# Attention normalizers as two f16 products of halves, and four row buffers for the expert gathers

### What does this kernel compute?

```python
xn = layernorm(x)
# graph: W is filled by scatter-add from 41,250 (dst, src, weight) entries
g = xn @ W.T + bias
# linear attention
q, k, v = split(xn @ W_qkv)
q = relu(rmsnorm(q, qn_w)); k = relu(rmsnorm(k, kn_w))        # 16 heads of 64
kv = einsum('hnd,hne->hde', k, v)
o = einsum('hnd,hde->hne', q, kv)
o = o / (einsum('hnd,hd->hn', q, k.sum(n)) + 1e-6)
x = x + g + o @ W_out + b_out
# experts, top 2 of 8, hidden size 256
t = rmsnorm(layernorm(x)) * norm_scale
y = sum over the two chosen e of prob_e * (swiglu(t @ w1[e] + b1[e]) @ w2[e] + b2[e])
x = x + layernorm(x) + y
```

### Which lines change?

The normalizer's product takes its queries as two f16 halves with an f16 mask, into the same bank. ScalarE makes the high half (`query_hi`) and GpSimd the low one (`query_lo`), each two units ahead, in two buffers. The queries are scaled down by 2^-10 through the query weights so that they fit f16, and the epsilon with them. The gathers get four row buffers, index tiles and semaphores in place of two, and the loops over blocks go by four.

```diff
 FOLD = SX / (SQ * SKV)
+SD = 2.0 ** -10
 EPS_LN, EPS_Q, EPS_T = 1e-5, 1e-6, 1e-5
...
         ks_sum = S([PAIRS]); ks_inv = S([PAIRS])
-        ln_st = S([2, 12]); ln_mv = S([2, 2]); ln_sd = S([2, 1]); ln_rs = S([2, 1]); tiny = S([8]); row_st = S([2, 8])
+        ln_st = S([2, 12]); ln_mv = S([2, 2]); ln_sd = S([2, 1]); ln_rs = S([2, 1]); tiny = S([8]); row_st = S([2, 8]); q_lo_odd = S([AW], F16)
         table_at = S.at
...
         kvt = tail([2, PAIRS * P], F16)
-        head_mask = tail([P])
+        head_mask = tail([P], F16)
         after_q = tail.at
...
         quarter_part = [tail([2, QUARTER], F16)]
+        q_hi = [tail([AW], F16) for _ in range(2)]; q_lo = [tail([AW], F16)]
+        q_lo.append(q_lo_odd)
         w_acc = view(C_AT, [WINDOWS * P])
...
         T2 = Place(table_at, TOP)
-        rows = [T2([D]) for _ in range(2)]
-        row_idx = [T2([1], I32) for _ in range(2)]
+        rows = [T2([D]) for _ in range(4)]
+        row_idx = [T2([1], I32) for _ in range(4)]
         rowT = [T2([2, KT, P], F16) for _ in range(2)]
...
         eps_mm = sem("eps_mm"); eps_ready = sem("eps_ready")
-        at_mm = sem("at_mm"); at_f = sem("at_f"); at_hi = sem("at_hi"); at_done = sem("at_done")
+        at_mm = sem("at_mm"); den_hi = sem("den_hi"); den_lo = sem("den_lo"); at_f = sem("at_f"); at_hi = sem("at_hi"); at_done = sem("at_done")
         acc_hi = sem("acc_hi"); acc_lo = sem("acc_lo")
...
         w_slot_in = sem("w_slot_in"); expert_ready = sem("expert_ready")
-        row_in = [sem(f"row_in{h}") for h in range(2)]; idx_ready = sem("idx_ready")
+        row_in = [sem(f"row_in{h}") for h in range(4)]; idx_ready = sem("idx_ready")
         rt_psum = sem("rt_psum"); rt_hi = sem("rt_hi"); rt_done = sem("rt_done")
...
             pool.memset(zeros, 0.0).then_inc(consts, 1)
-            for tile_, v in ((eps_x, EPS_LN / (SX * SX)), (eps_k, EPS_Q * 65536.0), (eps_den, 64e-12 * EPS_Q),
+            for tile_, v in ((eps_x, EPS_LN / (SX * SX)), (eps_k, EPS_Q * 65536.0), (eps_den, 64e-12 * EPS_Q * SD * SD),
                              (eps_b, EPS_LN), (eps_t, EPS_T / (ST * ST))):
...
+            def query_lo(unit):
+                g, j = divmod(unit, PAIRS)
+                pool.wait_ge(den_hi, unit + 1)
+                pool.tensor_tensor(q_lo[unit % 2], ut[:, j, g * AW:(g + 1) * AW], q_hi[unit % 2], ALU.subtract).then_inc(den_lo, 1)
+
             def attend_lo(j, g, unit):
+                if unit == 0:
+                    for early in range(2):
+                        query_lo(early)
+                if unit + 2 < AT_UNITS:
+                    query_lo(unit + 2)
                 pool.wait_ge(at_hi, unit + 1)
...
                                         compute_op=ALU.add).then_inc(y_added, 16)
-            gather(0, 0)
-            gather(1, 1)
+            for b in range(4):
+                gather(b, b)
             pool.wait_ge(p_ready, 1)
...
                 pool.wait_ge(rt_psum, b + 1)
-                gather(b + 2, b)
-            with pool.Fori(1, (BLOCKS - 3) // 2) as t:
-                for h in range(2):
-                    pool.wait_ge(rt_psum, 2 * t + h + 1)
-                    gather(2 * t + h + 2, h)
-                    add_block(2 * t + h - 2, h)
-            pool.wait_ge(rt_psum, BLOCKS - 2)
-            gather(BLOCKS - 1, (BLOCKS - 1) % 2)
-            for b in range(BLOCKS - 5, BLOCKS):
+                gather(b + 4, b)
+            for b in range(2, 4):
+                pool.wait_ge(rt_psum, b + 1)
+                gather(b + 4, b)
+                add_block(b - 2, b % 2)
+            with pool.Fori(1, (BLOCKS - 7) // 4) as t:
+                for h in range(4):
+                    pool.wait_ge(rt_psum, 4 * t + h + 1)
+                    gather(4 * t + h + 4, h)
+                    add_block(4 * t + h - 2, h % 2)
+            for b in range((BLOCKS - 7) // 4 * 4, BLOCKS - 4):
+                pool.wait_ge(rt_psum, b + 1)
+                gather(b + 4, b % 4)
+                add_block(b - 2, b % 2)
+            for b in range(BLOCKS - 6, BLOCKS):
                 add_block(b, b % 2)
...
                     pe.wait_ge(at_f, START + unit - 1)
-                pe.matmul(bank[unit_bank(unit)][:, 0:AW], head_mask, ut[:, j, g * AW:(g + 1) * AW], start=True, stop=True).then_inc(at_mm, 1)
+                pe.wait_ge(den_lo, unit + 1)
+                pe.matmul(bank[unit_bank(unit)][:, 0:AW], head_mask, q_hi[unit % 2], start=True, stop=False)
+                pe.matmul(bank[unit_bank(unit)][:, 0:AW], head_mask, q_lo[unit % 2], start=False, stop=True).then_inc(at_mm, 1)
...
                 for k in range(KT):
-                    mm = pe.transpose(bank[2 + 2 * s + k // 4][:, (k % 4) * P:(k % 4 + 1) * P], rows[s][:, k * P:(k + 1) * P], ident)
+                    mm = pe.transpose(bank[2 + 2 * (s % 2) + k // 4][:, (k % 4) * P:(k % 4 + 1) * P], rows[s][:, k * P:(k + 1) * P], ident)
                 mm.then_inc(rt_psum, 1)
...
                     for c, (l, r) in enumerate(((0, 0), (0, 1), (1, 0))):
-                        mm = pe.matmul(bank[6][:, :], rowT[s][:, l, k, :], arena16[:, bass.ds(off + (r * KT + k) * 512, 512)],
+                        mm = pe.matmul(bank[6][:, :], rowT[s % 2][:, l, k, :], arena16[:, bass.ds(off + (r * KT + k) * 512, 512)],
                                        start=(k == 0 and c == 0), stop=(k == KT - 1 and c == 2))
...
                 if not last:
-                    row_T(b + 1, 1 - s, q + s)
+                    row_T(b + 1, (s + 1) % 4, q + s // 3)
                 pe.wait_ge(expert_ready, need + 1)
...
             expert_block(0, 0, 0, first=True)
-            with pe.Fori(0, (BLOCKS - 3) // 2) as t:
-                expert_block(2 * t + 1, 1, t)
-                expert_block(2 * t + 2, 0, t + 1)
-            expert_block(BLOCKS - 2, 1, (BLOCKS - 2) // 2)
-            expert_block(BLOCKS - 1, 0, (BLOCKS - 1) // 2, last=True)
+            with pe.Fori(0, (BLOCKS - 3) // 4) as t:
+                for h in range(4):
+                    expert_block(4 * t + h + 1, (h + 1) % 4, t + (h + 1) // 4)
+            expert_block(BLOCKS - 2, (BLOCKS - 2) % 4, (BLOCKS - 2) // 4)
+            expert_block(BLOCKS - 1, (BLOCKS - 1) % 4, (BLOCKS - 1) // 4, last=True)
             act_T(BLOCKS - 1)
...
                 a_.wait_ge(eps_mm, g + 1)
-                a_.activation(eps_row[:, GRP[g][0]:sum(GRP[g])], bank[SQUARES[g]][:, 0:GRP[g][1]], ACT.Sqrt, bias=eps_den, scale=64e-12 / D).then_inc(eps_ready, 1)
+                a_.activation(eps_row[:, GRP[g][0]:sum(GRP[g])], bank[SQUARES[g]][:, 0:GRP[g][1]], ACT.Sqrt, bias=eps_den, scale=64e-12 * SD * SD / D).then_inc(eps_ready, 1)
+
+            def query_hi(unit):
+                g, j = divmod(unit, PAIRS)
+                if unit == 0:
+                    a_.wait_ge(q_evac, START + 3 * (KT - 1) + 1)
+                if unit >= 2:
+                    a_.wait_ge(at_mm, unit - 1)
+                a_.activation(q_hi[unit % 2], ut[:, j, g * AW:(g + 1) * AW], ACT.Copy).then_inc(den_hi, 1)
...
             def attend_hi(j, g, unit):
+                if unit + 2 < AT_UNITS:
+                    query_hi(unit + 2)
                 a_.wait_ge(at_f, START + unit + 1)
...
                             eps_part(0)
+                            for unit in range(2):
+                                query_hi(unit)
                         if u >= 4:
...
             v.wait_ge(qn_in, 16)
-            v.tensor_scalar(qnw, qnw, 1.0 / SW, None, ALU.mult).then_inc(qn_ready, 1)
+            v.tensor_scalar(qnw, qnw, SD / SW, None, ALU.mult).then_inc(qn_ready, 1)
```

### What did one profiled run look like?

How to read it: one execution, slowest core, us unless ns; L and a number is a source line. 1 busy time by engine, 2 the same in 40 slices (tenths; PEclk the granted TensorE clock), 3 DMA queues, 4 the chain that set the end, 5 groups by cost and what they waited for, 6 DMA issues and landing times.

```text
span 988.4 us, 16230 instructions
## 1 busy us (share of the span) xinstructions
PE 914.2 (92%) x5361; PEld 574.2 (58%) x5362; DVE 726.0 (73%) x1213; ACT 359.8 (36%) x613; POOL 176.5 (18%) x218
## 2 busy tenths in 40 slices
PE   4988999999998999998999999999489899999992
PEld 2656667677765655555666666666455454555550
DVE  5878999999999985378778888867845555555552
ACT  6646666665541115331112222212123233333331
POOL 1002000000000000014331333322212333333321
PEclk9999999999999999999999999999589999999997
DMA  9655676666653009910245555565589959885544
GB/s 333 219 159 160 197 226 207 202 196 206 208 191 118 23 23 218 357 45 21 63 140 173 159 163 168 167 178 173 197 305 322 310 112 303 258 252 123 124 85 64
DMA packets 89162, 176.59 MB, mean 179 GB/s; under 512 B 24824, under 2 KB 39160, under 8 KB 89088
## 3 DMA queue, kind: packets, MB, share of 16 engines
q1 hardware_dynamic: 81328, 147.50, 46.6%
q0 software_dynamic: 7776, 28.32, 12.8%
HBM read 113.63 MB, written 62.67 MB: 178 GB/s over the span
## 4 chain that ended last, share of the span: by engine, by line
PE 49%; DVE 22%; DMA 13%; issue 7%; ACT 5%; SPq 2%; POOL 2%; DVEq 1%; POOLq 0%; ACTq 0%
PE windows L1058 9%; PE bank L773 9%; PE bank L923 6%; PE bank L955 5%; DMA arena<-t_dram,arena 5%; PE bank L949 4%; PE bank L1076 4%; DMA split_dram<-arena 4%; DMA out_x<-arena 3%; DVE arena L1706 3%; DVE arena L1530 2%; DVE arena L1540 2%; PE bank L1049 2%; PE windows L805 1%; PE windows L806 1%
## 5 line engine op out<-in xcount | busy, mean ns | idle before, releaser
L773 PE MATMUL bank<-arena 128*125 128x512 f16 x960 | 215.7, 382 | 5.2 <-DVE arena L1498 5.2
L773 PEld LDWEIGHTS bank<-arena 128*125 128x125 f16 x960 | 130.4, 138 | 77.8 <-DVE arena L1498 5.6
L1058 PE MATMUL windows<-arena 128*128 x648 | 148.5, 379 | 0.7 <-issue 0.7
L923 PE MATMUL bank<-arena 128*128 128x416 f16 (+1 forms) x576 | 105.5, 339 | 0.0
L1058 PEld LDWEIGHTS windows<-arena 128*128 128x128 f16 x648 | 63.4, 98 | 65.6 <-issue 0.9
L955 PE MATMUL bank<-arena 128*125 128x512 f16 x432 | 96.9, 382 | 0.0
L949 PE MATMUL bank<-arena 128*125 128x512 f16 x432 | 96.2, 379 | 0.0
L923 PEld LDWEIGHTS bank<-arena 128*128 128x128 f16 x576 | 55.1, 97 | 43.2 <-issue 0.4
L955 PEld LDWEIGHTS bank<-arena 128*125 128x125 f16 x432 | 59.6, 138 | 34.1 <-issue 1.2
L949 PEld LDWEIGHTS bank<-arena 128*125 128x125 f16 x432 | 59.0, 137 | 33.2 <-issue 0.4
L1076 PE MATMUL bank<-arena 128*128 x324 | 74.4, 379 | 2.2 <-DVE arena L1945 2.2
(11 more groups left out here) (254 smaller groups left out, 1423.3 us busy)
## 6 DMA issues: line engine op xcount, KB each, us to landing
arena<-split_dram SPq DMA_DIRECT2D x56, 512.0 KB, 5.7
arena<-in_w_flat SPq DMA_DIRECT2D x44, 512.0 KB, 4.4
split_dram<-arena SPq DMA_DIRECT2D x88, 256.0 KB, 4.7
arena<-in_w_flat SPq DMA_DIRECT2D x40, 256.0 KB, 3.7
split_dram<-arena SPq DMA_DIRECT2D x80, 128.0 KB, 3.4
arena<-in_x SPq DMA_DIRECT2D x20, 448.0 KB
arena<-in_w_qkv SPq DMA_DIRECT2D x8, 1024.0 KB, 7.9
t_dram<-arena SPq DMA_DIRECT2D x10, 448.0 KB
```

Source lines behind the costliest of these rows:

```text
L773: mm = pe.matmul(bank[b][0:TT, :], xt[:, l, k, tok(i)], wkv[:, r, k, c0:c0 + 512], start=(k == 0 and n == 0), stop=(k == KT - 1 and n == 2))
L923: mm = pe.matmul(bank[u % 3][:, 0:n], wq[h][:, l, k, :], xt[:, r, k, a:a + n], start=(k == 0 and c == 0), stop=(k == KT - 1 and c == 2))
L1058: mm = pe.matmul(bank[6][:, :], rowT[s][:, l, k, :], arena16[:, bass.ds(off + (r * KT + k) * 512, 512)], start=(k == 0 and c == 0), stop=( ...
```

### How long did it take before?

| what | value |
|---|---|
| median of three runs | 993.45 us (992.82 to 999.14) |
| the profiled execution's own time | 990.29 us |
| its span | 988.4 us |
| TensorE matmuls busy, over the span | 914.2 us (92%) |
| VectorE, ScalarE, GpSimd busy, over the span | 726.0, 359.8, 176.5 us |
| 577 to 641 us (attention): TensorE, VectorE, ScalarE, GpSimd busy of 64.0 us | 62.86, 55.69, 13.89, 18.55 us |
| 752 to 788 us (experts): TensorE busy of 36.0 us; busy share of the DMA engines | 32.66 us; 1.01 |
| 887 to 961 us (experts): TensorE busy of 74.0 us; busy share of the DMA engines | 73.90 us; 0.57 |
| gathers on the chain of waits, from issue to landing | 8.31 to 11.11 us |

### What was expected?

The prediction took TensorE as attention's tightest engine and, in the experts, as busy except when gathered rows are late. From 993.45 us it took 2 for the normalizer and 6.5 for the gathers: 985 us, range 977 to 994.

### Faster or slower?

About level: a run takes 0.42% less time than it did.

The changed kernel takes 988.17 us (median of 20 runs, 984.3 to 994.38) against 992.52 us for the kernel before (20 runs, 987.52 to 999.14). The ratio is 0.9958 with a 95% interval of 0.9943 to 0.9973: 0.4% faster, about 4.2 us.

A forecast was written before the change was run, and what follows sets the result against it.

The forecast's parts named there:

- TensorE is the tightest engine: Attention, about 424 to 641 us: a tile of the mix takes about 25 us, nearly all TensorE matmuls back to back.
- The saving of 0.21 us per unit: Attention's normalizer product: two f16 products take about 0.22 us against 0.43 for f32, 8.4 us less over 40 units.
- the chain of waits run along VectorE: Attention, most of 599 to 637 us: waits run along VectorE, so only about 2 of 8.4 us is kept.
- GpSimd's 26 us of subtractions: Attention, strongest opposite case: they hold VectorE's two-input operations 13 us, giving about 1,000 us; slower by over 1% had 0.08.
- The gathers' term: Experts, 719 to 961 us: two more buffers cover all TensorE waits for late rows, 7.1 us; 6.5 us counted as gain.
- the additions: Experts: additions into the output follow at about 7 us, below a block's 8.9, so the end moves with TensorE.

### Why was the prediction right in its direction and half right in its size?

The forecast was 985 us, 8.5 below before, of which 2 were to come from the normalizer and 6.5 from the gathers. Measured were 988.17 us in the range of 977 to 994, 4.2 us below before, and within 1%, the likeliest class.

- **Main cause of the gain: the gathers no longer stop TensorE.** With four gather buffers and the old f32 normalizer the kernel took 986.43 us, a ratio of 0.9947 (0.9924 to 0.997); with the new normalizer and the two old gather buffers 991.73 us, 0.9991 (0.997 to 1.0012). In the changed kernel TensorE's wait for gathered rows fell from 7.1 to 0.2 us.
- **The step "TensorE is the tightest engine" of attention failed.** It rested on TensorE busy 62.86 of 64.0 us. In the steady tiles, with four normalizer products each, VectorE sets the pace: from 522 to 643 us it waits for TensorE nowhere, and a tile stayed at 25.6 us (25.97 in single tiles). TensorE's own work is 24.96 us of it before and 24.13 after, as measured with VectorE's reciprocals left out of both kernels. The saving of 0.21 us per unit was forecast rightly, and it turned into TensorE's wait for VectorE, which rose from 6.2 to 10.0 us. The forecast had seen the chain of waits run along VectorE and kept 2 us, a judgement and not a sum. They came out as 0.5 (218.14 us against 218.60 for the whole attention stretch, means of four and two profiles that scatter by more than that); the times with the new normalizer alone don't exclude 2 us.
- VectorE's pace isn't its work alone. From 522 to 643 us it waited 14.9 us before, and 17.5 after, for ScalarE's part of the split of the experts' weights, which runs beside attention a quarter at a time, and ScalarE 2.0 and 10.8 us for the store of the quarter before. Leaving out the reciprocals shows that VectorE's own work counts; what each of the others holds wasn't separated.
- The Trainium skill (Perfetto Trace Analysis, "Identifying the Most-Contended Engine") holds that the busy share of matmuls is a poor measure of how close TensorE is to its roofline, names the matmul operations against the peak and the busy share of weight loads in its place, and takes the busy share for VectorE. In picking VectorE the trace agrees: from 522 to 643 us of the kernel before, weight loads are busy 78.90 of 121.00 us, VectorE 105.89, and VectorE set the pace. But as a measure of this kernel's own limit the matmul share was near: matmuls were busy 117.44 of 121.00 us, 97%, and TensorE's own work was 24.96 of a tile's 25.60 us.
- **Parts of attention where TensorE did set the pace gained, and lost it again.** From the sixth unit to the ninth VectorE's step from unit to unit was 3.01 us with the f32 product and 2.80 with the new one, the whole saving. From unit 12 to unit 20 the four kernels with the new normalizer and its reciprocals took 51.4 to 53.0 us against 53.9 and 54.1. Around units 9 and 10 the product waited 2.3 us for GpSimd, whose subtraction stood behind two sums of 2.3 and 2.4 us; and ahead of the sums of squares TensorE's earlier arrival became a longer wait (below).
- **The fear that GpSimd's 26 us of subtractions would hold VectorE did not come true.** They took 32.3 us, yet without them a tile still took 25.68 us. Where the two meet, it was GpSimd's own operation that grew: 0.81 us for the subtraction against 0.69 for the one of the same shape on the results. The older collision stayed: a split of a weight quarter that came during a 2.81 us sum on GpSimd took 1.65 us, and one that began ahead of the sum 0.74. In the kernel before, two such splits of a tile took 2.37 and 2.39 us, so these older sums are part of VectorE's 25.6 us.
- The Trainium skill (SBUF — State Buffer, "SBUF: two separate sides") holds that a VectorE operation with two inputs in SBUF and a GpSimd operation that reads SBUF lock one shared pair of ports for a whole instruction, and that whoever comes second waits. The split of 1.65 against 0.74 us agrees with it.
- **The gathers' term was mis-sized: 6.5 us forecast, 3.6 in the profiles.** From the first transposes to the end, the kernels with two gather buffers took 269.4 to 269.7 us (three profiles, one of them without reciprocals), those with four 264.8 to 266.7 (four profiles, one of them without reciprocals; mean 265.96). The times alone are less sharp: four gather buffers alone saved 5.3 us by the ratio, with 3.0 to 7.5 as the interval. The step that failed was to take the removed wait as the gain. All of TensorE's waits in this stage fell from 10.0 to 7.1 us, as much as the stretch did in these two profiles: 6.9 us of waits for rows went, and others came. More gathers at the start slow the load of the second expert's weights from 16.1 to 19.3 us, and TensorE waits 2.0 to 3.1 us for it at the third block. In the profile of the changed kernel one addition into the output costs another 2.9 us (a block of 11.74 against 8.86 us). The forecast had the additions follow one another at about 7 us, below a block's 8.9; from 750 to 795 us they came 9.2 to 11.8 us apart. With four buffers for the finished blocks that wait is gone, but the kernel took 988.44 us, so it isn't the main limit.

That the extra gathers are what slows the weights is read from the traces, in all of which four gather buffers and the longer load go together; moving the gathers behind the weights wasn't tried.

### What carries over to other kernels?

An engine that is busy 98% by its matmul rows can still be the one that waits: look for the one place in the period where two engines meet, and see which of them arrives late. Shortening the other engine's work in both versions shows in two runs whether a saving is real and hidden. Don't book a wait that prefetching removes as gain in full: here 6.9 us of waits went and the stage became about 3.6 us shorter, and the load that came next took 3 us longer.

### What did the runs show that was not expected?

The new normalizer went with a loss of clock in one place. Ahead of the sums of squares TensorE waits for VectorE, 1.3 us before and 2.0 after. The windows of the changed kernel from there (busy us of each engine, then the granted clock):

```profile
443.90:446.40 2.50, 2.47 (x5) 1.26 (x6) 2.39 (x3) 0.01 (x1) 0.00 (x0) 0.64 0.02 7
446.40:450.00 3.60, 3.60 (x15) 2.13 (x15) 0.00 (x0) 1.40 (x3) 0.66 (x1) 0.78 0.55 184
```

Before, the same work ran at full clock:

```profile
439.80:441.50 1.70, 1.70 (x6) 0.93 (x7) 1.67 (x2) 0.00 (x0) 0.00 (x0) 1.00 0.00 0
441.50:445.00 3.50, 3.50 (x18) 2.29 (x17) 1.12 (x4) 1.41 (x3) 0.66 (x1) 1.00 0.55 183
```

1.00 is the level of 2.4 GHz; 0.64 and 0.78 are stretches partly at 1.2 GHz. VectorE's step from the fourth unit to the fifth took 6.42 us instead of 4.94. Three of the four kernels with the new normalizer and its reciprocals show 6.41 or 6.42; the one with the normalizer alone waited as long, kept its clock and took 4.73. That is 1.7 of the 2.7 us by which its attention stretch was shorter than the changed kernel's. So the wait alone doesn't decide it, and that the saving is the cause isn't shown: with the f32 product and four gather buffers a wait of 2.15 us at 535.5 us was followed by a granted clock of 0.50 (537.8 to 541.1 us), and one of 2.06 us in the kernel before by full clock.

The wait for the second expert's weights went with a loss of clock too. In the changed kernel with GpSimd's subtraction left out, a wait of 2.51 us was followed by a granted clock of 0.50 (744.3 to 747.6 us), the level of 1.2 GHz, and 13.24 us passed between the two sets of row transposes around the third block's products. In the changed kernel, which waited 2.06 us and kept the clock at 1.00, it was 11.10.

The part ahead of the change isn't steady: the first normalizer product started between 423.81 and 431.32 us in eight profiles, a spread larger than the whole gain. The experts stretch with two gather buffers repeated within 0.3 us.
